# Decoder layer on one core: segment sums by a scan, B and C first in the convolution, per-bank waits, instruction lists in a new order

## What was changed

- dt*A is transposed by TensorE into 16 rows of 128, copied out, stored to DRAM, and read back broadcast to all 128 partitions (1 MB for all tokens, 0.5 MB again for the second chunk). VectorE then forms the segment sums by a scan: state = (state + dt*A) * mask. There are six segments of 128x512; ScalarE takes their exponentials and GpSimd multiplies them by the masked C.B.
- The step arrays, the difference matmuls, the edge decays and the product with the carried state are gone. The mixing matmuls put out features by tokens: 256 tokens from the first chunk and 128 from the second accumulate in PSUM. So the gated output is no longer transposed, the gates are formed transposed too, D and norm are per partition, and the sum of squares is added by GpSimd and a matmul with a column of ones.
- The convolution takes blocks in the order 4, 5 (B, C), 0, 1, 2, 3.
- Banks are exchanged between the values' two halves, and several waits name the one bank that is needed; kn shares the memory of qn; the raw up weights, hq and hqT share another.
- All four lists (TensorE, ScalarE, VectorE, GpSimd) are in a new order.

Core of the diff (the lists are shown only where DVE and PE carry the mixer):

```diff
+SEGMENTS = [(0, 0, 2), (0, 2, 4), (1, 0, 4), (0, 4, 6), (0, 6, 8), (1, 4, 8)]
+BLOCKS = (4, 5, 0, 1, 2, 3)
...
+            "pe": ("m9a-1 ht2-1 hs2-1 ht3-1 hw0-1 m13-1 hw1-1 ht4-1 hs3-1 ht5-1 m9b-1 m15a-1 ht6-1 hs4-1 ht7-1 "
+                   "hw2-1 hw3-1 m15b-1 ht8-1 hs5-1 ht9-1 m18a-1 hw4-1 ht10-1 m18b-1 ht11-1 k3 hw5-1 hr-1 m23a-1 "
+                   "hb-1 m23b-1 m22-1 o2a o2b k5 k5b k11 k11b k9 f3 q3 f50 f51 f52 f53 q5 q5b f11a m3 f11b m5 f13a "
+                   "f13b mx0 q9 mx1 hs0 m12 mx2 mx3 ht0 mx4 hs1 ht1 mx5").split(),
...
+            "dve": ("m11-1 q10c-1 hx0-1 m7-1 m8-1 hx1-1 mi0-1 m10-1 mi1-1 mi2-1 ms0-1 hx2-1 mi3-1 ms1-1 mi4-1 ms2-1 "
+                    "m11a-1 hx3-1 mi5-1 m14-1 ms3-1 ms4-1 hx4-1 m11b-1 ms5-1 m17a-1 m17b-1 hx5-1 m0 k2-1 m19a-1 "
...
+            def spread(b):
+                sp_.wait_ge(*at(dta_copied, b, 1))
+                sp_.wait_ge(*at(dta_spread, b))
+                sp_.wait_ge(*at(late_spread, b))
+                sp_.dma_start(scratch.rearrange("h c t -> (h c) t"), dta_rows[:, :]).then_inc(dta_stored[0], 16)
+                sp_.wait_ge(*at(dta_stored, b, 16))
+                sp_.wait_ge(*at(segment_sum, b))
+                sp_.dma_start(dta_all[:, :, :], scratch.rearrange("h c t -> h (c t)").partition_broadcast(P)).then_inc(dta_spread[0], 16)
+                sp_.dma_start(dta_late[:, :, :], scratch[:, 1, :].partition_broadcast(P)).then_inc(late_spread[0], 16)
...
-            def chunk_steps(b, c):
...
-                pool.tensor_tensor(steps[:, c, :, :], upto[:, None, :].to_broadcast([P, HEADS, P]),
-                                   dta[:, c, :, None].to_broadcast([P, HEADS, P]), ALU.mult).then_inc(steps_ready[0], 1)
...
+            def decayed(u):
...
+                    pool.tensor_tensor(part, part, mix[:, None, :].to_broadcast([P, h1 - h0, P if late else TOKENS]),
+                                       ALU.mult).then_inc(decay_ready[0], 1)
+            def m21(b):
...
+                pool.tensor_tensor(ysq[:, 0:2, :], ysq[:, 0:2, :], ysq[:, 2:4, :], ALU.add).then_inc(squares_sum[0], 1)
+                pool.wait_ge(*at(squares_sum, b, 1))
+                pool.tensor_tensor(ysq[:, 0, :], ysq[:, 0, :], ysq[:, 1, :], ALU.add).then_inc(squares_sum[0], 1)
...
-            def differences(b, c, banks, free):
...
-                    pe.matmul(banks[g][:, :], after[:, :], steps[:, c, 4 * g:4 * g + 4, :].rearrange("p h t -> p (h t)"),
-                              start=True, stop=True).then_inc(diff_psum[0], 1)
...
-                    for h in range(HEADS):
-                        last = pe.matmul((A2, A3)[c][:, h * HDIM:(h + 1) * HDIM], decay[:, c, h, :],
-                                         xdt[:, c, h * HDIM:(h + 1) * HDIM], start=True, stop=True)
...
+                            pe.matmul((A2, A3)[g][HDIM * i:HDIM * (i + 1), m * TOKENS:(m + 1) * TOKENS],
+                                      xdt[:, 0, h * HDIM:(h + 1) * HDIM], decay_all[:, h, :], start=True, stop=False)
...
+                            last = pe.matmul((A2, A3)[g][HDIM * i:HDIM * (i + 1), m * TOKENS + P:(m + 1) * TOKENS],
+                                             xdt[:, 1, h * HDIM:(h + 1) * HDIM], decay_late[:, h, :], start=False, stop=True)
...
-                pe.matmul(A0[:, :], cb_off[:, :], xw[:, :], start=True, stop=True).then_inc(yoff_psum[0], 1)
...
-                        last = pe.transpose((A1, A2)[t][:, k * P:(k + 1) * P], yg[:, t, k * P:(k + 1) * P], ident[:, :])
...
+                    last = pe.matmul(A0[:, t:t + 1], ysq[:, 0, t * P:(t + 1) * P], ones[:, 0:1], start=True, stop=True)
...
-                    act.activation(decay[:, u // 2, 4 * (u % 2):4 * (u % 2) + 4, :],
-                                   (A0, A1, A2, A3)[u][:, :].rearrange("p (h t) -> p h t", h=4), ACT.Exp).then_inc(decay_exp[0], 1)
...
+                    act.activation(part, part, ACT.Exp).then_inc(decay_exp[0], 1)
...
+            def segment_sums(u):
...
+                    late, h0, h1 = SEGMENTS[u]
+                    dve.wait_ge(*at((dta_spread, late_spread)[late], b, 16))
+                    dve.wait_ge(*at(norm_psum, b))
+                    dve.tensor_tensor_scan(segment((decay_all, decay_late), u).rearrange("p h t -> p (h t)"),
+                                           segment((dta_all, dta_late), u).rearrange("p h t -> p (h t)"),
+                                           beyond[:, late, :], 0.0, ALU.add, ALU.mult).then_inc(segment_sum[0], 1)
...
-                dve.tensor_tensor(decay[:, c, :, :], decay[:, c, :, :], cb[:, c, None, :].to_broadcast([P, HEADS, P]),
-                                  ALU.mult).then_inc(decay_ready[0], 1)
```

More of the change, by code:

```diff
@@ L129, in decoder_layer @@
         xbcT = convt
-        zgate = sb("zgate", [P, NT, INNER])
+        zgate = sb("zgate", [P, NI, TOKENS])
         sp = sb("sp", [P, 10, NT * HEADS])
         dt = sb("dt", [P, NT, HEADS])
[L133 to L139, removed]
-        xdt = sb("xdt", [P, NT, INNER])
[L141 to L147, removed]
+        dta = sb("dta", [P, HEADS, NT])
+        dta_rows = sb("dta_rows", [HEADS * NT, P])
+        dta_all = sb("dta_all", [P, HEADS, TOKENS])
+        dta_late = sb("dta_late", [P, HEADS, P])
+        decay_all = sb("decay_all", [P, HEADS, TOKENS])
+        decay_late = sb("decay_late", [P, HEADS, P])
+        cb = sb("cb", [P, 3 * P])
+        xdt = sb("xdt", [P, NT, INNER])
+        ysq = decay_all[:, 0:NI, :]
         y_var = sb("y_var", [P, NT])
@@ L361, in decoder_layer, with segment @@
         out_ready = e("out_ready", NT)
+        scratch = nc.dram_tensor("dta_scratch", [HEADS, NT, P], F32).ap()
+        def segment(arrays, u):
+            late, h0, h1 = SEGMENTS[u]
+            return arrays[late][:, h0:h1, :]
         block = ctx.enter_context(nc.Block())
         ORDER = {
[3 rows of a table removed]
-                   "m15b hs4 ht7 hw2 m18a ht8 hs5").split(),
[3 rows of a table removed]
-                    "md3 hc7 he8 he9 hc8 hc9 he10").split(),
[3 rows of a table removed]
-                    "m10 m11 mi1 hx2 m11a mi2 m11b mi3").split(),
-            "pool": ("m1-4 k7-4 q6-4 q7-4 m11-4 m12-4 m18a-4 m18-4 m3-4 q2-4 k1-4 m18b-4 m22-4 f1-3 k6-3 q1-3").split(),
[3 rows of a table added]
+                   "f13b mx0 q9 mx1 hs0 m12 mx2 mx3 ht0 mx4 hs1 ht1 mx5").split(),
[4 rows of a table added]
+                    "ma1 m12").split(),
[3 rows of a table added]
+                    "m2 k10 f50 f51 f6 f52 f53 f7 f10a q6 f10b f12a q7 f12b m6 q8 m6b f14 q10 m6c").split(),
+            "pool": ("m1-6 mp2-21 f1-17 m22-14 k7-7 m21-13 mp1-11 mp0-11 m3-6 q6-8 mp3-11 k6-9 mp5-7 mp4-14 q7-6 "
+                     "q2-10 q1-9 k1-6").split(),
@@ L424, in turn @@
                     b = i - LAGS.get(name, LAGS[name[0]]) - int(more or 0)
-                    if isinstance(b, int) and (b < 0 or b >= BATCH or b == 0 and name in first):
+                    if b < 0 or b >= BATCH or b == 0 and name in first or b > 0 and name[0] == "w":
                         continue
@@ L466, in _ @@
                     store(i - MOST)
+                if i < BATCH:
+                    spread(i)
                 if i + 1 < BATCH:
@@ L486, in _ @@
                                pattern=[[-1, P]], channel_multiplier=1)
-            pool.affine_select(out=upto[:, :], in_=upto[:, :], compare_op=ALU.is_ge, fill=0.0, base=0,
-                               pattern=[[1, P]], channel_multiplier=-1)
-            pool.affine_select(out=after[:, :], in_=after[:, :], compare_op=ALU.is_ge, fill=0.0, base=-1,
-                               pattern=[[-1, P]], channel_multiplier=1).then_inc(s_cst, 1)
+            for t0 in (0, 2 * P):
+                pool.affine_select(out=since[:, t0:t0 + P], in_=since[:, t0:t0 + P], compare_op=ALU.is_ge, fill=0.0, base=0,
+                                   pattern=[[1, P]], channel_multiplier=-1)
+            for i, t0 in [(0, 0), (0, TOKENS)] + [(1, P * j) for j in range(4)]:
+                last = pool.affine_select(out=beyond[:, i, t0:t0 + P], in_=beyond[:, i, t0:t0 + P], compare_op=ALU.is_ge,
+                                          fill=0.0, base=-1, pattern=[[1, P]], channel_multiplier=-1)
+            last.then_inc(s_cst, 1)
             pool.wait_ge(s_par, 32)
@@ L569, in f1 @@
                 inverse_root(f_var, f_rstd, at(f_norm, b, 2 * NT + 2), f_rs)
-            turns(pool, ORDER["pool"], FIRST["pool"], LAST["pool"], {"m1": m1, "m3": m3, "m11": m11, "m12": m12, "m18": m18, "m18a": skip_input(0), "m18b": skip_input(1), "m22": m22, "q1": q1, "q2": q2, "q6": q6,
+            turns(pool, ORDER["pool"], FIRST["pool"], LAST["pool"], {"m1": m1, "m3": m3, **{f"mp{u}": decayed(u) for u in range(NS)}, "m21": m21, "m22": m22, "q1": q1, "q2": q2, "q6": q6,
                          "q7": q7, "k1": k1, "k6": k6, "k7": k7, "f1": f1})
@@ L612, in m3 @@
                 pe.wait_ge(*at(v_ready, b))
-                if not (isinstance(b, int) and b < 2):
```

(157 more changed lines are left out.)

263 lines of the change are left out of this document (119 added, 144 removed), and 53 rows, old and new, of tables (LAST, ORDER).

## The program it belongs to

```python
xBC = silu(conv4(xBC) + conv_b)            # 512 inputs, then B (128), then C (128)
dt = softplus(dt + dt_bias)                # 8 heads
dA = exp(dt * -exp(A_log))
def step(S, inp):                          # over the tokens
    S = dA_t * S + xdt_t * B_t
    y_t = einsum('bhpn,bn->bhp', S, C_t)
y = y + D * xh
y = y * silu(z)
y = y * rsqrt(mean(y * y) + 1e-05) * norm_w
return y @ out_proj_w.T
```

## Where the time went without the edit

| | before |
|---|---|
| median of 3 runs | 725.41 us (724.64 to 728.18) |
| profiled execution: its own time | 725.12 us |
| profiled execution: span | 723.1 us |
| mean granted TensorE clock | 0.976 of full |
| busy: PE / DVE / ACT / POOL | 631.1 / 513.5 / 409.0 / 137.9 us |
| chain that ended last | PE 55%, issue 18%, DVE 15%, ACT 5%, POOL 5%, DMA 1% |

### Profiler output for the unedited kernel

How to read it: one execution, slowest core, us unless ns; L and a number is a source line. 1 busy time by engine, 2 the same in 40 slices (tenths; PEclk the granted TensorE clock), 3 DMA queues, 4 the chain that set the end, 5 groups by cost and what they waited for, 6 DMA issues and landing times.

```text
span 723.1 us, 10233 instructions
## 1 busy us (share of the span) xinstructions
PE 631.1 (87%) x3458; PEld 422.6 (58%) x3466; DVE 513.5 (71%) x1325; ACT 409.0 (57%) x1003; POOL 137.9 (19%) x142
## 2 busy tenths in 40 slices
PE   2967899979998899979999899989999899976755
PEld 2554657746675656746675566746675566744442
DVE  2876587679857887688847887688857796663445
ACT  1744486267736486266846487276845486265703
POOL 1241032101501024200501023400512022200000
PEclk9989999999999999999999999999999999998986
DMA  8400000000000001000000000000000000000000
GB/s 323 166 30 0 1 1 30 0 7 10 30 2 0 15 2 30 0 1 16 1 30 0 15 1 1 29 1 16 1 30 0 16 1 1 1 0 1 0 15 15
DMA packets 10851, 15.25 MB, mean 21 GB/s; under 512 B 688, under 2 KB 9264, under 8 KB 10800
## 3 DMA queue, kind: packets, MB, share of 16 engines
q1 hardware_dynamic: 10800, 14.61, 5.8%
HBM read 12.51 MB, written 2.10 MB: 20 GB/s over the span
## 4 chain that ended last, share of the span: by engine, by line
PE 55%; issue 18%; DVE 15%; ACT 5%; POOL 5%; DMA 1%; SPq 0%; POOLq 0%; DVEq 0%; ACTq 0%
PE bank L600 10%; PE bank L834 5%; PE bank L809 5%; PE bank L782 4%; PE bank L719 4%; PE bank L795 4%; PE bank L692 3%; PE bank L643 3%; PE bank L660 2%; PE bank L625 2%; DVE conv L1234 2%; PE bank L592 2%; PE bank L858 2%; PE bank L583 2%; POOL steps L515 2%
## 5 line engine op out<-in xcount | busy, mean ns | idle before, releaser
L1055 ACT ACTIVATE pbuf<-bank,negmax 128x256 f32<-128x256 f32 x192 | 89.2, 477 | 18.4 <-DVE negmax L1398 15.9
L1398 DVE TENSOR_REDUCE negmax<-bank 128x4 f32<-128x1024 f32 x48 | 58.7, 1223 | 35.8 <-PE bank L782 35.8
L1065 ACT ACTIVATE pbuf<-bank 128x512 f32<-128x512 f32 x96 | 58.0, 604 | 33.9 <-PE bank L795 33.8
L1234 DVE SCALAR_TENSOR_TENSOR conv<-bank,cols,conv 128x255 f32<-128x255 f32 (+1 forms) x144 | 64.2, 470 | 3.8 <-ACT conv L924 3.6
L795 PE MATMUL bank<-ident,pbuf 128*128 128x128 f32 x384 | 60.9, 281 | 6.7 <-ACT pbuf L1065 3.8
L795 PEld LDWEIGHTS bank<-ident,pbuf 128*128 128x128 f32 x384 | 43.5, 143 | 34.4 <-issue 28.1
L994 ACT ACTIVATE kn<-bank,k_shift,k_rstd 128x512 f32<-128x512 f32 x16 | 12.5, 779 | 87.3 <-DVE k_shift L1176 87.3
L782 PE MATMUL bank<-kT,qT 64*128 64x256 f32 x384 | 55.1, 406 | 3.2 <-ACT pbuf L1055 3.0
L515 POOL TENSOR_TENSOR steps<-upto,dta 128x1024 f32<-128x1024 f32 x16 | 32.8, 2064 | 130.2 <-DVE dta L1222 130.2
L809 PE MATMUL bank<-pbuf,vals 128*64 128x256 f32 x384 | 50.3, 390 | 0.0
L625 PE MATMUL bank<-xnT,w_in 128*128 128x256 f32 x192 | 48.5, 397 | 0.8
(11 more groups left out here) (208 smaller groups left out, 1341.6 us busy)
## 6 DMA issues: line engine op xcount, KB each, us to landing
x_sb<-in_x SPq DMA_DIRECT2D x8, 256.0 KB, 2.7
c_sb<-in_ctx SPq DMA_DIRECT2D x8, 256.0 KB, 3.0
out<-y_out SPq DMA_DIRECT2D x8, 256.0 KB, 2.2
w_in<-in_in_proj_t SPq DMA_DIRECT2D x1, 1288.0 KB, 7.0
pbuf<-in_w_gate_t SPq DMA_DIRECT2D x1, 1024.0 KB, 14.1
qbuf<-in_w_up_t SPq DMA_DIRECT2D x1, 1024.0 KB, 13.6
hid<-in_w_down_t SPq DMA_DIRECT2D x1, 1024.0 KB, 14.4
w_k<-in_wk SPq DMA_DIRECT2D x1, 768.0 KB, 8.7
```

The source lines that it names most:

```text
L1055: last = act.activation(prob[:, n % 2, t, :], (C0, C1)[n % 2][:, t * TOKENS:(t + 1) * TOKENS], ACT.Exp, bias=negmax[:, n, t:t + 1], accum_ ...
L1065: act.activation(probT[:, n % 4, :, :], C2[:, :].rearrange("p (j t) -> p j t", j=NT), ACT.Copy).then_inc(probT_ready[0], 1)
L1234: dve.scalar_tensor_tensor(conv[:, m, back:TOKENS], (A2, A3, A0, A1, A2, A3)[m][:, 0:TOKENS - back], col("conv_w", m * TAPS + k), conv[:, ...
L1398: dve.tensor_reduce(negmax[:, 2 * p:2 * p + 2, :], C01[:, :, :].rearrange("p h (t j) -> p h t j", t=NT), op=ALU.max, axis=AX.X, negate=Tru ...
```

## Forecast, written ahead of the run

TensorE was taken to set the pace, busy 77.61 of 83 us a turn. Seven turns at 4.5 us gave 31 us, plus a few in the last batch, less the start: 32 us off, 693 us, range 671 to 718.

## Measured

Faster: a run takes 3.5% less time than it did.

| | before | after |
|---|---|---|
| median of runs | 725.28 us (724.64 to 728.18) | 700.74 us (699.46 to 701.06) |
| profiled execution: its own time | 725.12 us | 700.68 us |
| profiled execution: span | 723.1 us | 699.1 us |
| mean granted TensorE clock | 0.976 of full | 0.967 of full |
| busy: PE / DVE / ACT / POOL | 631.1 / 513.5 / 409.0 / 137.9 us | 593.3 / 544.5 / 402.2 / 167.5 us |

The ratio is 0.9646, 95% interval 0.9624 to 0.9667: 24.5 us less. TensorE has 37.8 us less to do, VectorE 31.0 us more and GpSimd 29.6 us more, and VectorE now holds the largest share of the chain.

A forecast was written before the change was run, and what follows sets the result against it.

The forecast's parts named there:

- TensorE sets the pace, so the time falls by what leaves TensorE: Steady state: TensorE, busy 77.61 of 83 us a turn, bounds the kernel, so its removed work is the gain.
- Nearly 6 us a turn leave TensorE: TensorE, each turn: difference matmuls 3.9 us, carried-state product 1.0, output turning 1.0, mixing 0.6 go; about 0.7 comes back.
- the mixing matmuls were to get 0.6 us cheaper: TensorE, each turn: mixing matmuls (4.0 us) become half as many and wider, saving about 0.6 us.
- VectorE's total hardly moves, 0.6 us a scan: VectorE, each turn: loses decay products (2.4 us) and two small products, gains six scans, 3.6 us (about 7 at half throughput).
- GpSimd, forecast about the same: GpSimd, each turn: trades step arrays (4.1 us) and two other products for six products of 512, about the same.
- The round trip through memory is just covered: Each turn: 1.5 MB, spread 8 us and store 3, hidden behind about 13 us of convolution work on VectorE.
- a late spread in every turn: Steady turns: VectorE holds back the next maxima and TensorE, some 6 us over the gain, about 735 us; slower 0.14.
- In the first batch the spread queues behind the weight loads and may cost 6 us: Start, first batch: the round trip through memory queues behind the weight loads, costing some 6 us.
- 4.5 of the 6 us over seven turns, and a few in the last: Whole kernel: 4.5 us of each turn's 6 counted over seven turns, 31 us, plus a few in the last batch.

## Looking back

### Why the total was forecast and its make-up was not

**The total.** 693 us (671 to 718) was forecast and 700.74 measured. The sign and the size hold, but the sum came out by errors of opposite sign: the start took 12.4 us instead of some 6, the scans cost twice their price, and the last turn and the reordered lists gave what no term had.

**The main cause of the 24.5 us.** The gain lies in one stage, and it comes from less work on TensorE together with the rearrangement of the other engines' work. Take the six maxima of the attention scores of each sequence as marks. Between the first and the sixth, where the next sequence's mixer runs among the attention heads, a turn takes 25.7 us instead of 29.4: 26.2 us over seven turns. The last turn gives 7.0 more, the rest of the other six turns 3.4, and the start takes 12.4 back. In that stage TensorE was busy for 29.10 of 29.22 us before, and VectorE for 26.52; now TensorE is busy for 23.25 of 25.80 us, and VectorE for all of them. So TensorE set the length of the stage before, and VectorE's list sets it now.

Neither part gives the gain alone. With 24.4 us of matmuls, over seven turns, taken off the old kernel, lists untouched, the time fell by 4.5 us only; with VectorE's decay products cut as well, by about 9 in all. With 27.0 us of matmuls (3.9 us a turn) put back into the changed kernel in that stage, the stage grew from 25.8 to 28.2 us, the time rose by 11.8 us, and the kernel was still about 14 us faster than the old one, which took 726.9 us beside it. So that work is worth 11.8 us with the new lists, and the other 14 come with the rearrangement and with the part of TensorE's saving that was not put back. How these 14 divide among the order, the products moved to GpSimd and B and C being ready first was not tried one by one; the six narrowed waits that could be undone are worth 6.4 us.

**"TensorE sets the pace, so the time falls by what leaves TensorE."** This step failed. It was read from the busy share: 77.61 of 83 us in a turn. In that stage TensorE did set the pace, but other paths ended right behind it. In the turn read above its work there shrank by 5.9 us and the stage by 3.4, for then VectorE was busy throughout. The busy time between the first and last maxima did fall by about as much as the time (549.2 to 510.0 us against 595.1 to 558.7), which looks like proof and is not: the old kernel lost 15.5 us of TensorE's busy time in the run with less work there and gave 4.3. The place decides. The same four matmuls a sequence, added to the changed kernel, cost 25.0 us ahead of the values, where TensorE projects without a break, and 11.8 among the heads.

**"Nearly 6 us a turn leave TensorE."** About right: 39.2 us in seven turns, 5.6 each. One term was wrong: the mixing matmuls were to get 0.6 us cheaper by being half as many and wider. They are as many as before, 32 instructions a turn, and take 4.1 us against 4.0.

**"VectorE's total hardly moves, 0.6 us a scan."** Mis-sized. A scan of 512 elements takes 1.21 us where no GpSimd product runs beside it and 1.47 on average over all 48. VectorE's busy time in 83 us rose from 64.34 to 69.81, and between the first and last maxima, over seven turns in both kernels, from 441.2 to 461.2. GpSimd, forecast about the same, went from 16.14 to 22.33. The Trainium skill ("DVE: opcode table, instruction layouts, handler registers and perf-mode slots", section "Datapath and trigger behaviour") has this scan at half throughput, and the trace agrees: 1.21 us for 512 elements, where the old decay product took 1.22 for 1024. With the scans cut to half their length the kernel took 682.72 us, 18.0 less, so their price is on the path; GpSimd's products beside them got shorter too, and no run separates the two.

**"The round trip through memory is just covered."** It is, with room. In the steady turn the store was issued at 329.6 us and landed in 1.4 instead of 3; the two spreads landed 4.7 and 6.0 us after they were issued at 331.0 and 331.4, not 8, and the first scan started at 340.1. VectorE's convolution and maxima in between took 9.1 us from the first spread's issue, less than the 13 of the forecast, and still enough:

```profile
329.63 0.33 SPq L472 DMA_DIRECT2D dta_scratch<-dta_rows  x1
331.00 0.33 SPq L475 DMA_DIRECT2D dta_all<-dta_scratch  x1
331.38 0.43 SPq L476 DMA_DIRECT2D dta_late<-dta_scratch  x1
```

The strongest way to the other side that was named, a late spread in every turn, did not occur.

**"In the first batch the spread queues behind the weight loads and may cost 6 us."** Wrong in cause and size. The first spread left at 29.1 us and landed as fast as the others (4.3 to 4.9 us). The start lost 12.4 us: 3.9 of them because VectorE waits for w_out ahead of the context's norm (moving that scaling later gave 697.20 us). About 4 more, by an estimate from two sets of rows, are TensorE's clock: TensorE stood idle from 77.1 to 80.75 us and again from 83.6 to 87.6, and from 81 to 95 us its granted clock was 0.50, the lower of its two levels (1.2 GHz). The last four groups of matmuls ahead of the first maxima (87.6 to 97.0 us) took 8.8 us in all; the same four in a steady turn, at a granted clock of 1.00, took 4.7. In the old kernel that last stretch, 80.1 to 84.7 us, had a granted clock of 1.00. For the rest, nothing in the first sequence covers the chain of scans, products and sums of squares; with half the scans the first maxima came 7.7 us earlier.

**"4.5 of the 6 us over seven turns, and a few in the last."** By luck near the truth: six turns gave 4.3 us each and the last 11.1, of which 7.0 lie ahead of the first maxima of sequence 7, where three gate and up pieces of sequence 6 no longer stand; no run moved them alone. The reordered lists had no term in the sum.

### What to carry to other kernels

A busy share near 93% in a turn doesn't say that work taken off that engine is collected: ask, in the stage where the work lies, what ends second, and by how little. The same work added at two places of a turn can cost twice as much at one of them, so an experiment that puts work back tests the place where it is put. A round trip through memory is cheap when its consumer's engine has other work queued; a start-up that waits for a late weight on an in-order engine is not, and here it showed in the first 20 us of the timeline. Read the granted clock of the start as well: by the estimate above it took about as much as that wait.

### What the runs showed of the hardware

Scans and GpSimd's products slow each other. The groups of the changed kernel (min/median/max ns):

```profile
L1281 DVE TENSOR_TENSOR_SCAN decay_all<-dta_all,beyond x32: 1195/1212/2230, 37.3 to 590.1; 128x512 f32<-128x512 f32 x32
...
L550 POOL TENSOR_TENSOR decay_all<-decay_all,cb x32: 1266/1292/2199, 40.3 to 594.9; 128x512 f32<-128x512 f32 x32
```

The long ones run side by side: in one turn two scans took 3.35 us together while GpSimd's first two products took 4.21.

```profile
347.75 3.35 DVE L1281 TENSOR_TENSOR_SCAN decay_all<-dta_all,beyond 128x512 f32<-128x512 f32 x2
```

```profile
347.97 4.21 POOL L550 TENSOR_TENSOR decay_all<-decay_all,cb 128x512 f32<-128x512 f32 x2 [24.12 <-DVE cb L1289]
```

Beside each other a scan and a product take about 2.2 us instead of 1.2 and 1.3. The Trainium skill ("GPSIMD Engine Reference", section "Specifications") has GpSimd share its SBUF interfaces with VectorE and names contention with VectorE instructions that have two SBUF inputs, as the scan has; the trace agrees, by these numbers. All 48 scans together took 70.8 us (46.1 for those of all tokens, 24.7 for those of the second chunk), and at 1.21 us each they would take 58.1: this costs VectorE about 13 us over the kernel, an estimate from these sums.
